# Slot codes in the routing, rotations in pairs, and down weights fetched in rows of 256 columns

**Trace summary.** The page is one execution under the profiler, slowest core; times in us unless marked ns, Lnnn a source line. Parts: engine busy times, 40 slices in busy tenths (PEclk is TensorE's granted clock), DMA queues, the critical chain, the costliest instruction groups (busy, mean ns, idle before and its releaser), DMA issues.

```text
span 386.2 us, 8649 instructions
## 1 busy us (share of the span) xinstructions
PE 343.2 (89%) x2711; PEld 252.9 (65%) x2711; DVE 250.7 (65%) x721; ACT 181.7 (47%) x343; POOL 251.3 (65%) x506
## 2 busy tenths in 40 slices
PE   5798688898999879999999999999999986988943
PEld 3686555575665546589999999999855543545532
DVE  4878778989899757556555454444863429367756
ACT  2684667787878754545555555555521001010100
POOL 5566488777778666235666667787937757756650
PEclk9989789999999987999999999999999998999999
DMA  8950244465767455899987835779753433425331
GB/s 236 229 129 3 87 140 148 139 183 164 189 173 206 141 152 153 233 231 304 303 279 238 264 137 174 248 248 317 260 167 94 119 95 120 123 86 147 95 111 54
DMA packets 73036, 66.81 MB, mean 173 GB/s; under 512 B 9053, under 2 KB 68701, under 8 KB 72993
## 3 DMA queue, kind: packets, MB, share of 16 engines
q1 hardware_dynamic: 66433, 49.30, 42.9%
q0 software_dynamic: 6144, 16.79, 13.9%
q10 hardware_dynamic: 416, 0.18, 0.4%
HBM read 36.78 MB, written 29.23 MB: 171 GB/s over the span
## 4 chain that ended last, share of the span: by engine, by line
PE 59%; DVE 15%; another core or an unknown queue 10%; issue 7%; ACT 7%; DMA 1%; DVEq 0%; ACTq 0%
PE bank L665 16%; PE bank L690 9%; PE bank L604 7%; PE bank L639 5%; DVE xall L1339 4%; PE bank L418 3%; PE bank L555 3%; PE bank L487 3%; PE bank L437 3%; PE bank L459 2%; PE bank L530 2%; PE bank L624 2%; ACT xall L869 2%; ACT xall L861 2%
## 5 line engine op out<-in xcount | busy, mean ns | idle before, releaser
L1517 POOL DMA_INDIRECT xs_d<-spare,slot_i x64 | 64.1, 1001 | 31.9 <-PE bank L459 9.4
L1609 POOL DMA_INDIRECT wall<-y_d,y_row x64 | 61.3, 957 | 32.9 <-issue 18.0
L665 PE MATMUL bank<-xall,spare 128*128 x508 | 63.8, 278 | 0.0
L1544 POOL COPY spare<-wall 128x256 f32 x127 | 50.2, 419 | 18.9 <-PE bank L665 10.2
L1293 DVE TENSOR_TENSOR spare<-bank,spare 64x512 f32<-64x512 f32 (+1 forms) x64 | 44.1, 690 | 27.8 <-ACT spare L910 26.9
L665 PEld LDWEIGHTS bank<-xall,spare 128*128 128x128 f32 x508 | 59.4, 192 | 2.1
L604 PE MATMUL bank<-xnT,xall 128*128 128x512 f32 x128 | 57.7, 595 | 1.6 <-issue 1.4
L923 ACT ACTIVATE spare<-bank 128x512 f32<-128x512 f32 (+1 forms) x62 | 33.7, 593 | 25.4 <-PE bank L690 19.1
L861 ACT ACTIVATE xall<-bank 98x1024 bf16<-98x1024 bf16 x32 | 32.9, 1028 | 24.6 <-PE bank L437 18.2
L624 PE MATMUL bank<-xall 128*128 128x256 f32 x128 | 31.8, 397 | 11.9 <-issue 7.1
L886 ACT ACTIVATE xall<-bank 128x512 f32<-128x512 f32 x16 | 9.3, 596 | 69.9 <-remote 32.7
(11 more groups left out here) (174 smaller groups left out, 624.1 us busy)
## 6 DMA issues: line engine op xcount, KB each, us to landing
y_d<-spare SPq DMA_DIRECT2D x31, 512.0 KB, 3.6
wall<-in_wg SPq DMA_DIRECT2D x16, 256.0 KB, 4.6
wall<-in_wu SPq DMA_DIRECT2D x16, 256.0 KB, 4.9
wdn<-in_wd SPq DMA_DIRECT2D x16, 256.0 KB, 4.6
spare<-xs_d SPq DMA_DIRECT2D x32, 128.0 KB, 3.4
small<-xs_d SPq DMA_DIRECT2D x32, 128.0 KB, 2.9
wall<-in_x SPq DMA_DIRECT2D x4, 512.0 KB, 5.8
base_d<-spare SPq DMA_DIRECT2D x16, 128.0 KB
```

The costliest lines, as they stand in the source:

```text
L665: ins = pe.matmul(up_bank_of(G)[:, j * P:(j + 1) * P], wcur[i % NW][:, c * 2 * F:(c + 1) * 2 * F], x_half[c][:, bass.ds(o, P)], start=c == ...
L1517: pool.indirect_dma_start(out=xs_d, out_offset=bass.IndirectOffsetOnAxis(ap=slot_i[:, T, k:k + 1], axis=0), in_=x_n[b][:, t, :], in_offset ...
L1544: pool.tensor_copy(wcur[i % NW].rearrange("p (c g f) -> p c g f", c=NC, g=2), wall[:, bass.ds(o, WE)].rearrange("p (g c f) -> p c g f", c= ...
L1609: pool.indirect_dma_start(out=yk[:, T, k, :], out_offset=None, in_=of, in_offset=bass.IndirectOffsetOnAxis(ap=y_row[:, T, k:k + 1], axis=0 ...
```

**Starting point.**

| | before |
|---|---|
| median of 3 runs | 388.66 us (386.01 to 389.09) |
| the profiled execution: its time, its span | 387.54 us, 386.2 us |
| mean granted PE clock | 0.972 of full speed |
| PE, DVE, ACT, POOL busy | 343.2, 250.7, 181.7, 251.3 us |
| moved by DMA | 66.81 MB, 173 GB/s over the span |

**Task.**

```python
xn = layernorm(x)                                  # x: 4 x 512 x 256, float32
# attention: 16 heads of 16, one K and V head, window of 64, rotary on 8 of the 16 dims
q, k, v = xn @ Wq, xn @ Wk, xn @ Wv
q, k = apply_rope(q), apply_rope(k)
attn = softmax(q @ k.T / 4 + window_mask) @ v @ Wo + bo
# experts: E = 64 of hidden size 64, K = 4 of them for each token
topk_idx = top_k(xn @ router_w + router_bias, 4)
w = softmax(xn @ router_w)[topk_idx];  w = w / w.sum()
routed = sum_k w[k] * (silu(xn @ wg[e_k]) * (xn @ wu[e_k])) @ wd[e_k]
shared = sum_s (silu(xn @ swg[s]) * (xn @ swu[s])) @ swd[s]      # 2 of hidden size 256
out = x + attn + routed + shared
```

**Modification.** Five things, in one change.

- **Slot codes.** The rank that PE computes for each token and expert is scaled by 64, and the expert's number is added to it, so that one number holds slot and expert. The eight largest of a row then give both, and the search for the position of each maximum (max_index over the 64 experts, 16 times) goes away.
- **Routing steps.** The steps of the routing are spread in another way over the tiles; expert_row comes before place(T).
- **Rotations in pairs.** POOL rotates two tiles of queries in one set of four instructions (the tables of cosines and sines are laid out to fit), and its scatters go out at up to 5 in a tile with fewer waits.
- **Down weights fetched.** SP fetches the 64 x 256 down weights of each block from DRAM, at a row read from a register, into a ring of 8 pairs of blocks. The resident copy of them and POOL's copies (L1563) go away.
- **Down products of 256 columns.** The hidden values of even blocks lie in partitions 0 to 63 and those of odd blocks in 64 to 127. Each block has one matmul of 64 rows by 256 columns into its pair's bank, where it had two of 128 columns. DVE's hidden products are 64 x 256 elements, where they were 64 x 512.

```diff
-LIFT = 2.0 ** 14
+CODE = 64.0
+LIFT = 2.0 ** 20
+ROUND = 1.5 * 2.0 ** 23
...
-        "before": (part[:, None] < part[None, :]),
-        "ones": np.ones((P, P)),
+        "before": CODE * (part[:, None] < part[None, :]),
+        "ones": CODE * np.ones((P, P)),
...
-    rope = [ar.take(H * 2 * ROT).rearrange("p (h i d) -> p h i d", h=H, i=2) for _ in range(2)]
+    rope = [ar.take(2 * H * 2 * ROT).rearrange("p (t h n) -> p t h n", t=2, h=H) for _ in range(2)]
...
+    ring = wdn[:, NT * E:NT * E + NPAIR * D].rearrange("p (i d) -> p i d", d=D)
+    wd_rows = wd.rearrange("e f d -> (e f) d")
...
-    ROUTE = ((1, 1, 1), (1, 0, 1))
-    route_at = lambda T: ROUTE[T] if T < len(ROUTE) else (0, 0, 2 - T % 2 if T < 12 else 1)
+    ROUTE = ((1, 1, 0, 1), (1, 1, 0, 0)) + ((0, 0, 1, 0),) * 6 + ((0, 0, 1, 1),) + ((0, 0, 0, 1),) * 4 + ((0, 0, 0, 2),)
+    route_at = lambda T: ROUTE[T] if T < len(ROUTE) else (0, 0, 0, 1)
     EXPERT_ROW, EXPONENTS, BIAS_AT = 13, 4, 18
-    SCATTERED_AT = lambda T: 6 if T in (NT - 4, NT - 3) else 4
+    SCATTERED_AT = lambda T: 5 if T else 0
+    ROTATED_AT = {2: 6, 3: 8, 5: 10, 7: 12, 9: 14}
+    roped_with = lambda T: T + 1 if T < TPB else TPB + 1 + (T - TPB) // 2
...
-            pe.wait_ge(s["down_weights"], in_group(G).stop)
+            for q in pairs_of(G):
+                sem, n = pair_loaded(q)
+                pe.wait_ge(sem, n)
...
-                j = i % GS
-                for half, o in enumerate(y_banks(G)):
-                    rows64 = slice(half * F, (half + 1) * F)
-                    ins = pe.matmul(o[:, j * P:(j + 1) * P], hT[G % 2][rows64, j * P:(j + 1) * P],
-                                    down_weights_of(G)[j][rows64, :],
-                                    start=True, stop=True)
-                    if i == in_group(G).stop - 1:
-                        ins.then_inc(s["down"], 1)
+                j, odd = i % GS // 2, i % 2
+                half = slice(odd * F, (odd + 1) * F)
+                ins = pe.matmul(y_banks(G)[odd][:, j * D:(j + 1) * D], hT[G % 2][half, j * P:(j + 1) * P],
+                                ring[half, i // 2 % NPAIR, :], start=True, stop=True)
+                if i + 2 >= in_group(G).stop:
+                    ins.then_inc(s["down"], 1)
...
+            chain(dve.scalar_tensor_tensor(starts, starts, CODE, k16["ramp"][:, 0:E].unsqueeze(1).to_broadcast([P, 2, E]),
+                                           ALU.mult, ALU.add))
...
+                chain(dve.tensor_scalar(gate_of[:, ts, :], pos8[:, ts, 0:TOPK], -LIFT - (CODE - 1.0) / 2.0, 1.0 / CODE, ALU.add,
+                                        ALU.mult))
+                dve.tensor_scalar(slot_i[:, ts, :], gate_of[:, ts, :], ROUND, -ROUND, ALU.add, ALU.add).then_inc(s["slots"], 1)
...
-            for i in range(4):
-                for t in range(4 * i, 4 * i + 4):
-                    ins = dve.max_index(arg8[:, t, :], pos8[:, t, :], lifted[:, t, :])
-                chain(ins)
-                yield
-                if i == 1:
-                    dve.wait_ge(s["logit"], 2)
-                    chain(dve.tensor_reduce(emax, logit, AX.X, ALU.max))
-                    dve.tensor_tensor(expo, logit, emax.unsqueeze(2).to_broadcast([P, NT, E]),
-                                      ALU.subtract).then_inc(s["shifted"], 1)
-                    yield
-            chain(dve.tensor_copy(expert, arg8[:, :, 0:TOPK]))
-            chain(dve.tensor_scalar(pos8[:, :, 0:TOPK], pos8[:, :, 0:TOPK], -LIFT, None, ALU.add))
-            dve.scalar_tensor_tensor(y_row[:, :, :], expert, float(P), pos8[:, :, 0:TOPK], ALU.mult,
-                                     ALU.add).then_inc(s["rows"], 1)
+            dve.wait_ge(s["logit"], 2)
+            chain(dve.tensor_reduce(emax, logit, AX.X, ALU.max))
+            yield
+            dve.tensor_tensor(expo, logit, emax.unsqueeze(2).to_broadcast([P, NT, E]), ALU.subtract).then_inc(s["shifted"], 1)
+            dve.wait_ge(s["slots"], 2)
+            chain(dve.tensor_scalar(expert, pos8[:, :, 0:TOPK], -LIFT, None, ALU.add))
+            chain(dve.scalar_tensor_tensor(expert, slot_i[:, :, :], -CODE, expert, ALU.mult, ALU.add))
+            dve.scalar_tensor_tensor(y_row[:, :, :], expert, float(P), slot_i[:, :, :], ALU.mult, ALU.add).then_inc(s["rows"], 1)
...
-            for half in (slice(0, F), slice(F, P)):
-                ins = dve.tensor_tensor(hT[G % 2][half, 0:n], up_bank_of(G)[F:P, 0:n], sg[0:F, 0:n], ALU.mult)
+            by_pair = lambda v: v.rearrange("p (j o t) -> p j o t", o=2, t=P)
+            for odd in range(2):
+                m = (n // P + 1 - odd) // 2
+                ins = dve.tensor_tensor(hT[G % 2][odd * F:(odd + 1) * F, 0:m * P].rearrange("p (j t) -> p j t", t=P),
+                                        by_pair(up_bank_of(G)[F:P, :])[:, 0:m, odd, :], by_pair(sg[0:F, :])[:, 0:m, odd, :],
+                                        ALU.mult)
...
-        def rotate(T):
-            t = T % TPB
-            pool.wait_ge(s["proj_q"], T + 1)
-            q = qk[:, T, 0:H, :]
-            x12 = q[:, :, 0:2 * ROT].rearrange("p h (i d) -> p h i d", i=2)
-            over = lambda v: v[:, t * ROT:(t + 1) * ROT].unsqueeze(1).unsqueeze(1).to_broadcast([P, H, 2, ROT])
-            if T:
-                pool.wait_ge(s["roped"], T)
-            pool.tensor_tensor(rope[0], x12, over(k32["cos"]), ALU.mult)
+        def rotate(lo, hi):
+            pool.wait_ge(s["proj_q"], hi)
+            x12 = qk[:, lo:hi, 0:H, 0:2 * ROT]
+            n, t = hi - lo, lo % TPB
+            over = lambda v: v[:, 2 * ROT * t:2 * ROT * (t + n)].rearrange("p (t d) -> p t d", t=n).unsqueeze(2).to_broadcast([P, n, H, 2 * ROT])
+            a, b = [r[:, 0:n] for r in rope]
+            first, second = slice(0, ROT), slice(ROT, 2 * ROT)
+            if lo:
+                pool.wait_ge(s["roped"], roped_with(lo - 1))
+            pool.tensor_tensor(a, x12, over(k32["cos"]), ALU.mult)
             yield
-            prep(pool.tensor_tensor(rope[1], x12, over(k32["sin"]), ALU.mult))
+            prep(pool.tensor_tensor(b, x12, over(k32["sin"]), ALU.mult))
             yield
-            pool.tensor_tensor(x12[:, :, 0], rope[0][:, :, 0], rope[1][:, :, 1], ALU.subtract)
+            pool.tensor_tensor(x12[:, :, :, first], a[:, :, :, first], b[:, :, :, second], ALU.subtract)
             yield
-            pool.tensor_tensor(x12[:, :, 1], rope[0][:, :, 1], rope[1][:, :, 0], ALU.add).then_inc(s["roped"], 1)
+            pool.tensor_tensor(x12[:, :, :, second], a[:, :, :, second], b[:, :, :, first], ALU.add).then_inc(s["roped"], 1)
...
-            pieces = rotate(T + TPB) if T < NT - TPB else iter(())
+            lo = ROTATED_AT.get(T, NT)
+            pieces = rotate(lo, lo + 2) if lo < NT else iter(())
             for i in range(SCATTERED_AT(T)):
-                if T > 0:
-                    if i < 2:
-                        pool.wait_ge(s["by_query"], PER_T * T + 2 * i + 2)
-                    elif i == 2:
-                        pool.wait_ge(s["by_key"], PER_T * (T - 1) + 3)
-                    else:
-                        pool.wait_ge(s["weighted"], QB * (T - 1) + min(i, 4) - 2)
+                if T > 0 and i == 0:
+                    pool.wait_ge(s["by_query"], PER_T * T + 2)
                 next(slots, None)
...
-        def pick_down(G):
-            if G == 0:
-
-                pool.wait_ge(s["max_T"], NT)
-            elif G < OTHER_DOWN:
-                pool.wait_ge(s["down"], 2 * G)
-            elif G == OTHER_DOWN:
-                pool.wait_ge(s["g_T"], XB)
-            else:
-                pool.wait_ge(s["down"], 2 * (G - 1))
-            for i in in_group(G):
-                if i < E and i % EG == 0:
-                    pool.wait_ge(s[f"wdn{i // EG}"], LOADS["wdn"])
-                o = pool.snap(down_reg[G % 2][i % GS], min_val=0, max_val=(E - 1) * P)
-                pool.tensor_copy(down_weights_of(G)[i % GS], wdn[:, bass.ds(o, P)]).then_inc(s["down_weights"], 1)
-            if G + 1 < NGRP:
-                find_down(G + 1)
...
+        row_reg = [[ctx.enter_context(sp.register(f"row{n}_{i}")) for i in range(GS)] for n in range(2)]
+
+        def load_down(G):
+            sp.load(row_reg[G % 2][0:len(in_group(G))], wslice[0:1, 1, G * GS:in_group(G).stop])
+            for i in in_group(G):
+                q, odd = divmod(i, 2)
+                if odd == 0 and q >= NPAIR:
+                    sp.wait_ge(s["down"], 2 * ((q - NPAIR) * 2 // GS + 1))
+                o = sp.snap(row_reg[G % 2][i % GS], min_val=0, max_val=(E - 1) * F)
+                sp.dma_start(ring[odd * F:(odd + 1) * F, q % NPAIR, :],
+                             wd_rows[bass.ds(o, F), :]).then_inc(s[f"wd{q % NPAIR}"], 16)
...
+            if G + 2 < NGRP:
+                load_down(G + 2)
```

(147 more changed lines are left out.)

3 lines of the change are left out of this document (removed).

**Estimate beforehand.** PE was taken to bound the groups of blocks, while in the attention the engines take turns. Gains of 4 + 3 + 3, 10 us, less 1 us for traffic, took 388.7 to 379.7, called 380 us, range 372 to 389.

**After the run.** Change in run time: +22.6%.

| | before | after |
|---|---|---|
| median | 389.21 us (10 runs, 386.01 to 394.39) | 476.89 us (10 runs, 473.96 to 481.82) |
| ratio, 95% interval | | 1.2257 (1.2211 to 1.2304) |
| profiled execution: time, span | 387.54, 386.2 us | 473.5, 472.2 us |
| mean granted PE clock | 0.972 | 0.917 |

What follows compares the result with a forecast made beforehand.

Steps and rivals of the forecast that it cites:

- the fetched down weights: Groups of blocks: doubled traffic of down weights, 256 KB in each group, set against the gains at 1 us.
- My strongest way to a slower kernel: Groups: fetched weights queue behind stores and block loads, PE waits some 0.4 us each, 393 us; chance of slower 0.10.
- gain in the attention: Attention: sixteen position searches gone, paired rotations and no early down loads save 3 us.
- Down products of 256 columns, 0.14 us less in each group: 32 groups: half the weight loads cut the down matmuls from 1.09 to 0.95 us, 4 us in all.
- POOL's copies gone: Later groups: without copies of down weights the up matmuls regain 0.19 us in about 15 groups, 3 us.
- The last stage: After the groups: it starts sooner and keeps its length, with no gain of its own.

**Why the prediction was wrong.**

I forecast 380 us, 9 us less than before; the kernel takes 476.89 us. The measured outcome has two causes, both new waits that no busy time shows.

**Main cause: SP can't issue the fetches fast enough.** The forecast priced the fetched down weights by their bytes alone, 1 us in all for 256 KB in each group. What they cost is the issuing engine. In a plain late group SP spends 0.58 us on the store, 0.52 us on the gap with the read of four rows into registers and 2.46 us on four fetches, 3.61 us for a group that PE does in 3.07 us; with one more load of 512 KB it was 4.82 us. In an early group, where SP also loads four blocks of tokens, it was 6.12 us, and PE took 4.04 us before. The groups grew from 109.8 to 163.2 us, by 29 us in the first thirteen and by 24 us in the rest. The run that shows the cause fetched the same 256 KB with one DMA from a fixed place, without the reads of registers: the groups took 113.7 us and the kernel 429.5 us, with DMA's share up from 0.70 to 0.94. With four fetches from fixed places they took 148.1 us, so the number of DMAs is worth 34 us and the rows from registers 15 us. The step that failed is the choice of what to price: the traffic, which with all else in the change leaves the groups 3.9 us above before, and not SP's time per DMA, though SP has 127 fetches to issue where it had 16 loads of down weights, all ahead of the groups.

My strongest way to a slower kernel had the fetched weights queue behind stores and block loads and PE wait 0.4 us in each group, 393 us in all. PE did wait for fetched weights, but 10.7 us in all, in six groups. The larger wait is the other way round, of the stores for SP to be done with the fetches, and the loss is (163.2 - 109.8) / 32 = 1.67 us in each group.

**Second cause: scatters too close together.** I expected 3 us of gain in the attention, from fewer instructions on DVE and POOL and from the early down loads that go away. It grew by 33 us instead. The change lets the five scatters of a tile go after one wait, and rotates queries in only five tiles, so that nothing stands between many scatters: 33 of the 63 distances from one scatter to the next are under 1.4 us, in runs of up to five, where there were 7. In such a burst PE's results are told to the other engines up to 5.5 us late. With the old waits put back alone the kernel took 450.43 us and the attention 182.7 us, not 206.9; with a needless clearing of 0.27 us ahead of scatters that had no rotation beside them, 447.6 us and 178.7 us; and the kernel before with its scatters freed in the same way took 405.17 us in one execution, not 389.68. The forecast didn't speak of the waits that the change takes away at all. They looked like limits on POOL; they also kept the scatters apart.

**The expected gains, one by one.**

- Down products of 256 columns, 0.14 us less in each group, 4 us in all: the direction was right, the size wrong. With both losses taken out, the down products of a group take 1.06 us for 1.09, 0.03 us less, 1 us in all. So the same elements in half as many products save almost nothing. That two products of 64 rows share the array is an inference from the times (a pair of 128 columns took 272 ns, one product of 128 rows 224 ns).
- POOL's copies gone, 0.19 us in each of 15 late groups, 3 us: wrong. The up products of a late group take 1.98 us without them too. POOL's busy time in the groups fell from 76.72 to 46.50 us, and none of it reached PE. The reading behind this term had PE wait for POOL, but the trace shows only the reverse: from 230 to 276 us POOL's copies waited 2.6 us for PE, and the up products had no idle time before them. What makes 1.98 us of 1.79 was not tested.
- A gain in the attention, 3 us: not seen in any run. With the scatters spaced out the attention still took 178.7 us, for 173.9 before. That run adds POOL's clearings and still has some late results, so what the new routing is worth by itself stays open.
- The last stage starts later, but keeps its length, as forecast: 102.1 us for 102.5. It took 107.4 and 108.2 us in two other runs that don't touch it, at a granted clock of 0.91 and 0.93 where it was 0.98. But the run with the clearings had 103.3 us at 0.93, so the clock alone doesn't explain it.

Both losses add up. With the old waits and one fetch in each group together, the kernel took 400.37 us, 76.5 us less than the changed one, and the rest of the change is still not a gain: the medians are 11 us apart. The two profiled executions are 15.4 us apart, 5.9 us of it in the attention, 3.8 in the groups, where DMA runs at a share of 0.94 and a store was waited for 6.11 us, and 5.7 in the last stage. What causes this rest is open.

**What to carry to other kernels.**

Before work is moved to an engine that only issues DMAs, count its DMAs and register loads in the stage and set its time, here some 0.6 us for each DMA issued right behind another and 0.5 us for each gap with a read of registers, beside the period of the bound engine. SP's slack is read from its own waits, since the page doesn't count its issues as busy. And a wait that seems only to hold an engine back may space its DMAs: look at what else stops when they go out back to back, before it is taken away.

**What the runs showed of the hardware.**

- Behind runs of five and six indirect scatters of 128 rows of 1 KB, 1.27 us apart, the signals of PE came up to 5.5 us late, at a DMA share of 0.37 from 117 to 120 us. With scatters 1.5 us apart the result of the transposes was late in five of fifteen tiles, by 0.8 to 2.5 us. With close scatters mostly one at a time, it was late in one of the recorded twelve, by 1.0 us. It is shown that the distance does most of it (28 of 33 us). What is shared, and whether PE's work or only its signal is late, is not.
- The late signals appear in the profile as waits for something "remote" or "another core or an unknown queue", though one core runs. Such a wait on an engine that waits only for PE is worth a look at what DMAs are in flight.
- PE's clock suffers with it: PE did nothing from 119.1 to 122.0 us, from 121 to 127 us its clock was granted at 0.50 (1.2 GHz), and it was back at 1.00 (2.4 GHz) from 128 us, after PE had worked again since 122 us.
- The issue of a DMA by SP isn't a constant. The store of 512 KB has a median of 0.36 us before, 0.58 us in the changed kernel and 0.37 us with one fetch in each group. It goes by whether another issue stands right before it: stores behind a pause take 0.36 us in the median in all three (in the changed kernel there is only one), and those right behind another DMA 0.43, 0.58 and 0.47 us.
- A read of four registers from SBUF took SP 0.30 us in 21 of 32 cases and 0.41 to 0.93 us in the others, most of them right behind the issue of another load.
